# Value products of the cross layers in groups of eight slots instead of four

## The chip, the cores and the metric

The kernel runs on all eight cores of one Trainium2 chip. Each core computes four of the 32 sequences on its own; the weights and the mask go to every core. The metric is device microseconds of the slowest core for one execution. Engines are named as in the profile: PE (TensorE matmuls), PEld (its weight loads), DVE (VectorE), ACT (ScalarE), POOL (GpSimd), SP (the DMA queue's engine).

## What is computed

The reference is a two-layer gated block: cross-attention to a long context, a small graph of attention cells, cross-attention again with a mask over the keys, and a mixture of experts. The change touches only the two cross-attentions. Cut to what matters:

```python
# layer 0 (no mask); x: 32 x 100 x 128, ctx: 32 x 1444 x 128, 16 heads of 8
q = (x1 @ wq.T).reshape(b, n, HEADS, HEAD_DIM).transpose(0, 2, 1, 3)
k = (x2 @ wk.T).reshape(b, m, HEADS, HEAD_DIM).transpose(0, 2, 1, 3)
v = (x2 @ wv.T).reshape(b, m, HEADS, HEAD_DIM).transpose(0, 2, 1, 3)
dots = jnp.einsum('bhnd,bhmd->bhnm', q, k) * SCALE
attn = jax.nn.softmax(dots, axis=-1)
out = jnp.einsum('bhnm,bhmd->bhnd', attn, v)
out = out.transpose(0, 2, 1, 3).reshape(b, n, DIM)
return out @ wo.T + bo
# layer 1: the same with logits masked to -1e9 where mask is false
x = x + jnp.tanh(g_xattn[0]) * _L0_xattn_ref(_layernorm(x, axis=-1), ctx_1024, ...)
```

## The kernel before

Both cross layers are built by `cross_attention` (L432). A core works through its four sequences (batches b = lo to hi-1) in turns of 48 slots (SLOTS = 4 x 12). One slot is one chunk of 128 keys and four heads: `of_slot` (L586) maps slot i to half f of the heads, key chunk ch and first head pair.

Each engine has its own program, written in the same order of slots, and they meet at counting semaphores. In slot s of batch b:

- PE, `turn` (L799): `exp_piece` (L749) makes the scores of the slot in one of two PSUM banks `exp_ps`; in layer 1 a matmul with the mask comes first (L760), then two score matmuls (L764). It waits for the exponentials of two slots before (L757). Then, in some slots, `values` (L769) multiplies finished probabilities with the values. Then `max_piece` (L724) makes one piece of raw products, for the row maxima of 30 slots ahead, in one of three banks `max_ps` (L736). Other work stands behind these in fixed slots: `out_transpose`, `out_back`, `out_product` for the batch before, nine preparation steps `prep` for the batch after next in slots 1, 4, 7, 10, 14, 22, 26, 30, 34 (all batches of layer 0, the first two of layer 1), the next queries, and `turn_parts` (L739, L744) in slots 21 and 45, which places the maxima.
- ACT: `exponentials` (L900, L904) reads the score bank and writes one of eight probability buffers `probs`. It waits for `pv_mm`, so that the buffer has been read by the value products, and for the scores. Between them stand the copies of the preparation steps (L870 to L889), `place_max` (L891, L895) in slots 21 and 45 and the copy of the summed outputs `out_sums` (L907) in slot 1.
- DVE: the maxima (L973 with the mask, L976 without), the split of the maxima into parts (`split_max`, L978 to L995) in slots 18 and 42, the normalisation and the split of the next queries, the division of the outputs.

`values(n, w)` sums over the keys of GROUP slots. It stands behind the scores of slot GROUP*w + GROUP + 1, one slot after the group is complete, and the last group of a batch in slot 1 of the next; after the last batch it stands alone (L857). A group takes two slots at a time; each pair of slots has four matmuls that write four strips of 32 partitions of one PSUM bank `o_ps`, with 18 weight columns each. The trace shows each of these fp32 matmuls as two rows. The counter `pv_mm` goes up by one for each group, VALUES = SLOTS // GROUP to a batch.

What sets the order around the change is thus written out by hand: `values_at` (L541) gives the slots of the groups, and PE runs everything in that order.

Of the kernel before, what the change touches and what calls it, by code (L numbers as in the profile page):

```python
# [9 lines left out]
ACT = mybir.ActivationFunctionType  # L10
# [4 lines left out]
B, S, D = 32 // CORES, 100, 128  # L15
SK = 1444
P = 128
# [9 lines left out]
def chunk_keys(c):  # L27
    return P if c < CH - 1 else LASTK
# [195 lines left out]
def after(eng, sem, value):  # L224

    if not isinstance(value, int) or value > 0:
        eng.wait_ge(sem, value)
# [204 lines left out]
def cross_attention(nc, ctx, sh, A, layer, xs, following):  # L432
# [3 lines left out]
    SCALE = float(XD) ** -0.5  # L436
# [6 lines left out]
    SLOTS, HALF = 4 * CH, 2 * CH  # L443
    SPLIT_SLOT, PLACE = HALF - 6, HALF - 3
    PREP = 9
    LEAST = -3e38
    LEAD = 6

    c = ExitStack()
    with c:  # L450
        def sb(name, shape, dt=F32):
            return c.enter_context(nc.sbuf_tensor(f"x{layer}_{name}", shape, dt))
# [9 lines left out]
        max_parts = sb("max_parts", [S, XH, len(COLS)])  # L462
        top, rest = sb("top", [S, XH]), sb("rest", [S, 2, XH])
        parts = sb("parts", [S, PAIRS, 3, 2], BF16)
        probs = [sb(f"probs{r}", [P, 4 * S]) for r in range(8)]
        oT = sb("oT", [P, 4 * S])
        rden, o_n, o_nT = sb("rden", [S, XH]), sb("o_n", [S, D]), sb("o_nT", [D, S])
        bo = None if masked else sb("bo", [S, D])
# [4 lines left out]
        def bank(name):  # L473
            return c.enter_context(nc.psum_tensor(f"x{layer}_{name}", [P, 512], F32))

        max_ps = [bank(f"max_ps{r}") for r in range(3)]
        exp_ps = [bank(f"exp_ps{r}") for r in range(2)]
# [57 lines left out]
        def runs(b):  # L535
            return b >= lo

        GROUP = 4
        VALUES = SLOTS // GROUP

        def values_at(b, s):  # L541

            if s % GROUP != 1:
                return []
            if s == 1:
                return [(b - 1, VALUES - 1)] if b > lo else []
            return [(b, (s - GROUP - 1) // GROUP)]

        SUMS = 1

        def maxima_at(b, s):

            t = (b - lo) * SLOTS + s
            if t < -LEAD:
                of_half = MAXES // 2
                pieces = [k for k in range(of_half) if k * (HALF - LEAD) // of_half == t + HALF]
            else:
                pieces = [t + LEAD + MAXES // 2]
            return [(lo + k // MAXES, k % MAXES) for k in pieces if k < B * MAXES]
# [26 lines left out]
        def of_slot(i):  # L586

            f, s = i // HALF, i % HALF
            return f, s // 2, 4 * f + 2 * (s % 2)

        with nc.Block() as block:
# [90 lines left out]
            def _(pe):  # L682
# [86 lines left out]
                def values(n, w):  # L769

                    pe.wait_ge(xs.exp_out, n * SLOTS + GROUP * (w + 1))
                    if w == 0:
                        after(pe, xs.o_out, n)
                    for i in range(GROUP * w, GROUP * (w + 1), 2):
                        f, ch, pair0 = of_slot(i)
                        for tile in range(4):
                            pair, t = pair0 + tile, tile % 2
                            mm = nc.tensor.matmul(o_ps[32 * tile:32 * tile + 2 * (XD + 1), f * 2 * S:(f + 1) * 2 * S],  # L778
                                                  v[n % 3][:, ch, 2 * pair:2 * pair + 2, :].rearrange("k h d -> k (h d)"),
                                                  probs[(i + tile // 2) % (2 * GROUP)][:, t * 2 * S:(t + 1) * 2 * S],  # L780
                                                  start=(ch == 0 and f == 0), stop=(ch == CH - 1), skip_group_check=True)
                    mm.then_inc(xs.pv_mm, 1)

# [71 lines left out]
                for b in range(lo - 1, hi):  # L855
                    turn(b)
                values(hi - 1, VALUES - 1)  # L857
                out_transpose(hi - 1)
                out_back(hi - 1)
# [3 lines left out]
            def _(act):  # L863
# [35 lines left out]

                def exponentials(n, i):  # L900
                    k = chunk_keys(of_slot(i)[1])
                    after(act, xs.pv_mm, (n * SLOTS + i) // GROUP - 1)
                    act.wait_ge(xs.exp_mm, n * SLOTS + i + 1)
                    nc.scalar.activation(probs[i % (2 * GROUP)][0:k, :], exp_ps[i % 2][0:k, 0:4 * S], ACT.Exp, scale=SCALE  # L904
                                         ).then_inc(xs.exp_out, 1)

                def out_sums(n):  # L907
# [1347 lines left out]
def build_program(nc, A, out):  # L2255
    nc.disable_value_cache = True
    with ExitStack() as ctx:
        sh = shared(nc, ctx)
        mw = MoeWeights(nc, ctx, ctx, sh)
        with ExitStack() as held:  # L2260
            xs = Cross(nc, ctx, held, sh)
            with ExitStack() as weights:
                cw = CellWeights(nc, ctx, weights, sh)
                cross_attention(nc, ctx, sh, A, 0, xs, cw)
                cell_ffn(nc, ctx, sh, cw, xs)
            cross_attention(nc, ctx, sh, A, 1, xs, mw)
        moe_ffn(nc, ctx, sh, A, mw)
        stored = ctx.enter_context(nc.semaphore("stored"))
        with nc.Block() as block:
            @block.sync  # L2270
            def _(sp):
                sp.dma_start(out.rearrange("b s d -> s b d"), sh.x[:, :, :]).then_inc(stored, 16)
                sp.wait_ge(stored, 16)
# [21 lines left out]
```

## Time and profile before

| what | value |
|---|---|
| median of 3 runs | 702.79 us (702.15 to 737.27) |
| the profiled execution | 701.21 us |
| its span on the slowest core (core 4) | 699.5 us |
| spans of the eight cores | 691.8 to 699.5 us |
| PE busy in the span | 617.6 us, 88% |
| DVE busy | 462.5 us, 66% |
| ACT busy | 392.7 us, 56% |
| stretch of layer 0 on core 4 | about 60 to 232 us |
| stretch of layer 1 on core 4 | about 400 to 577 us |

The busy time of PE is modelled: matmuls are pipelined, each row shows its whole passage, and rows overlap. What an instruction holds of PE is read from the starts of the rows, not from their lengths. The times of the timeline are us from the span's start, on core 4. A row of the timeline merges instructions of one kind that follow each other; the number behind x counts them, and what stands in brackets is the idle time of the engine before it and what ended that.

### The profile page before, as it was taken

How to read it: one execution, taken by the hardware profiler on the slowest of the kernel's cores; microseconds unless marked ns; L12 is line 12 of the kernel's file. 1: busy time of each engine (PE TensorE's matmuls, PEld its weight loads, DVE VectorE, ACT ScalarE, POOL GpSimd, SP SyncE). 2: the span in 40 equal slices, each digit the busy share in tenths (PEclk: the TensorE clock that was granted, in tenths of full speed). 3: DMA queues.
4: the chain of work that ended last, by engine and by line, in shares of the span. 5: the costliest groups of instructions: out<-in, count | busy, mean ns of one | idle time of the engine just before them, and what ended most of it. 6: DMA issues, size and time to landing. Idle time of an engine off the chain costs nothing. (4 is left out here: it accounts for less than half of the span.)

```text
span 699.5 us, 14459 instructions; the slowest of 8 cores (691.8 to 699.5 us)
## 1 busy us (share of the span) xinstructions
PE 617.6 (88%) x5125; PEld 373.7 (53%) x5125; DVE 462.5 (66%) x1366; ACT 392.7 (56%) x1005; POOL 139.2 (20%) x197
## 2 busy tenths in 40 slices
PE   5569999999998699999955899999999987996996
PEld 3324455555554466666631355556555545654875
DVE  4458878778783388888886777787777705554122
ACT  3403767677677377777730265666666653873341
POOL 3210101101011177677630010010000005400000
PEclk9856999999999899999975599999999996996999
DMA  5999478397596600000002113905900007000000
GB/s 133 160 200 122 79 137 113 91 113 161 135 122 124 76 3 1 1 2 1 2 1 70 27 43 98 119 5 129 119 2 1 3 1 217 24 2 0 1 1 12
DMA packets 32791, 46.37 MB, mean 66 GB/s; under 512 B 12350, under 2 KB 19654, under 8 KB 32720
## 3 DMA queue, kind: packets, MB, share of 16 engines
q1 hardware_dynamic: 30760, 44.67, 36.6%
q10 hardware_dynamic: 1960, 0.79, 0.8%
q8 instruction: 41, 0.67, 0.5%
q14 instruction: 30, 0.25, 0.2%
HBM read 34.74 MB, written 10.31 MB: 64 GB/s over the span
## 5 line engine op out<-in xcount | busy, mean ns | idle before, releaser
L904 ACT ACTIVATE x_probs<-x_exp_ps 128x400 f32<-128x400 f32 (+1 forms) x384 | 183.9, 505 | 97.2 <-PE x_exp_ps L764 90.8
L736 PE MATMUL x_max_ps<-x_k_st,x_q_st 96*100 96x512 bf16 (+1 forms) x384 | 158.5, 425 | 21.9 <-DMA x_q_st<-x_q_dram 16.5
L973 DVE CUSTOM_DVE_ANT_0 x_piece_masked<-x_max_ps,x_mask_q 100x512 bf16<-100x512 f32 (+1 forms) x192 | 118.9, 657 | 39.0 <-PE x_max_ps L736 36.0
L976 DVE TENSOR_REDUCE x_max_parts<-x_max_ps 100x1 f32<-100x512 f32 (+1 forms) x192 | 115.6, 653 | 34.2 <-PE x_max_ps L736 31.9
L764 PE MATMUL x_exp_ps<-x_q_st,x_k_st 102*128 102x200 bf16 (+1 forms) x768 | 130.4, 253 | 7.4 <-ACT x_probs L904 5.4
L764 PEld LDWEIGHTS x_exp_ps<-x_q_st,x_k_st 102*128 102x128 bf16 (+1 forms) x768 | 70.3, 100 | 65.1 <-ACT x_probs L904 21.1
L736 PEld LDWEIGHTS x_max_ps<-x_k_st,x_q_st 96*100 96x100 bf16 x384 | 49.8, 130 | 76.8 <-DVE x_max_parts L976 23.6
L778 PE MATMUL x_o_ps<-x_probs,x_v 128*18 128x200 f32 x1536 | 84.4, 336 | 1.6 <-ACT x_probs L904 1.6
L760 PE MATMUL x_exp_ps<-x_mask_k,ident_bf 128*128 128x400 bf16 x192 | 65.7, 342 | 3.7 <-ACT x_probs L904 3.7
L648 POOL TENSOR_TENSOR x_k_parts<-x_k_rest,x_k_parts 128x512 bf16<-128x512 f32 (+1 forms) x24 | 26.3, 1102 | 155.1 <-ACT x_k_parts L889 155.1
L895 ACT ACTIVATE x_q_st<-x_misc,row_side 6x400 bf16<-6x400 f32 x32 | 17.1, 580 | 64.5 <-PE x_misc L744 64.5
L1470 ACT ACTIVATE cell_probs<-cell_s_ps,cell_neg_top 100x100 f32<-100x100 f32 x192 | 50.7, 355 | 0.2 <-DVE cell_neg_top L1521 0.2
L778 PEld LDWEIGHTS x_o_ps<-x_probs,x_v 128*18 128x18 f32 x1536 | 35.6, 97 | 27.8 <-issue 15.4
L1344 POOL TENSOR_TENSOR cell_probs<-cell_probs,cell_sums 100x400 f32<-100x400 f32 x48 | 41.0, 854 | 34.4 <-DVE cell_sums L1528 34.4
L1353 POOL TENSOR_TENSOR cell_k_bd<-cell_kT,head 128x400 f32<-128x400 f32 x48 | 41.0, 855 | 4.7 <-ACT cell_kT L1496 4.7
L1379 PE MATMUL cell_s_ps<-cell_k_bd,cell_qT 128*100 128x400 f32 x96 | 41.0, 509 | 0.0
L1521 DVE TENSOR_REDUCE cell_neg_top<-cell_s_ps 100x4 f32<-100x400 f32 x48 | 27.6, 575 | 14.4 <-PE cell_s_ps L1379 14.4
L2234 DVE SCALAR_TENSOR_TENSOR moe_xi<-moe_t_ps,moe_gate,moe_xi 100x128 f32<-100x128 f32 x32 | 9.0, 344 | 40.1 <-PE moe_t_ps L2010 40.1
L760 PEld LDWEIGHTS x_exp_ps<-x_mask_k,ident_bf 128*128 128x128 bf16 x192 | 20.0, 104 | 23.1 <-ACT x_probs L904 13.8
L74 POOL TENSOR_TENSOR moe_ln_rstd<-moe_ln_var,minus_half 100x2 f32<-100x2 f32 x6 | 4.2, 700 | 137.2 <-DVE moe_ln_var L96 137.2
L74 POOL TENSOR_TENSOR x_ln_rstd<-x_ln_var,minus_half 100x1 f32<-100x1 f32 x8 | 4.4, 551 | 132.0 <-DVE x_ln_var L96 131.9
L1477 ACT COPY cell_probsT<-cell_t_ps 100x400 f32<-100x400 f32 x48 | 23.7, 493 | 11.2 <-PE cell_t_ps L1387 9.0
(253 smaller groups left out, 972.7 us busy)
## 6 DMA issues: line engine op xcount, KB each, us to landing
x_k_st<-x_k_dram SPq DMA_DIRECT2D x42, 361.0 KB, 13.4
x_k_dram<-x_k_parts SPq DMA_DIRECT2D x24, 361.0 KB, 5.6
x_ctx_raw<-in_ctx SPq DMA_DIRECT2D x8, 704.0 KB
x_k_st<-x_k_dram SPq DMA_DIRECT2D x12, 180.5 KB, 8.7
x_q_st<-x_q_dram SPq DMA_DIRECT2D x42, 50.0 KB, 2.3
moe_w<-in_L_ffn_w SPq DMA_DIRECT2D x1, 2048.0 KB, 10.2
x_q_dram<-x_q_par SPq DMA_DIRECT2D x7, 150.0 KB, 2.2
cell_Wq<-in_L_ffn_Wq SPq DMA_DIRECT2D x1, 384.0 KB
```

What stands on the lines that cost most here:

```text
L736: nc.tensor.matmul(max_ps[i % 3][0:S, 0:w], q_st[r][0:SPLIT, h // 2, (h % 2) * S:(h % 2) * S + S], k_st[r][0:SPLIT, h // 2, c0:c0 + w], st ...
L760: nc.tensor.matmul(out.rearrange("k (h q) -> k h q", h=4), sh.ident_bf[:, 0:k], mask_k[:, ch, :].unsqueeze(1).to_broadcast([P, 4, S]), sta ...
L764: mm = nc.tensor.matmul(out[:, t * 2 * S:(t + 1) * 2 * S], k_st[r][0:FOLD, pair0 + t, ch * P:ch * P + k], q_st[r][0:FOLD, pair0 + t, :], s ...
L778: mm = nc.tensor.matmul(o_ps[32 * tile:32 * tile + 2 * (XD + 1), f * 2 * S:(f + 1) * 2 * S], v[n % 3][:, ch, 2 * pair:2 * pair + 2, :].rea ...
L904: nc.scalar.activation(probs[i % (2 * GROUP)][0:k, :], exp_ps[i % 2][0:k, 0:4 * S], ACT.Exp, scale=SCALE).then_inc(xs.exp_out, 1)
L973: nc.vector.tensor_tensor_reduce(piece_masked[:, i % 2, 0:w], piece, mask_q[:, c0:c0 + w], 1.0, LEAST, ALU.add, ALU.max, max_parts[:, h, j ...
L976: nc.vector.tensor_reduce(max_parts[:, h, j:j + 1], piece, AX_X, ALU.max).then_inc(xs.max_out, 1)
L1344: nc.gpsimd.tensor_tensor(p, p, sums[u % RING][:, :].unsqueeze(2).to_broadcast([S, PART, S]), ALU.mult).then_inc(norm_done, 1)
L1353: nc.gpsimd.tensor_tensor(k_bd[m % 2][:, h0:h0 + PART, :], kT[m % 2][:, :].unsqueeze(1).to_broadcast([D, PART, S]), sh.head8[:, h0:h0 + PA ...
L1379: nc.tensor.matmul(s_ps[u % 2][0:S, 0:PART * S], qT[m % 2][:, :], k_bd[m % 2][:, PART * i:PART * i + PART, :].rearrange("d h k -> d (h k)" ...
L1470: ins = nc.scalar.activation(probs[u % RING][:, h, :], s_ps[u % 2][0:S, h * S:h * S + S], ACT.Exp, bias=neg_top[u % 2][:, h:h + 1], scale=1.0)
L1521: nc.vector.tensor_reduce(neg_top[u % 2][:, :], s_ps[u % 2][0:S, 0:PART * S].rearrange("q (h k) -> q h k", h=PART), AX_X, ALU.max, negate= ...
```

## The change

The value products are made for eight slots at a time instead of four. `GROUP` goes from 4 to 8, so a batch has six groups, in slots 9, 17, 25, 33, 41 and slot 1 of the next batch, in place of twelve in slots 5, 9, 13 and so on. The probability buffers go from eight to twelve, numbered by slot modulo 12 in place of modulo 2 x GROUP. The exponential of a slot waits until the group that read its buffer twelve slots earlier is done. Each matmul is the same as before, and there are as many.

```diff
+    PROBS = 12
...
-        probs = [sb(f"probs{r}", [P, 4 * S]) for r in range(8)]
+        probs = [sb(f"probs{r}", [P, 4 * S]) for r in range(PROBS)]
...
-        GROUP = 4
+        GROUP = 8
...
-                                                  probs[(i + tile // 2) % (2 * GROUP)][:, t * 2 * S:(t + 1) * 2 * S],
+                                                  probs[(i + tile // 2) % PROBS][:, t * 2 * S:(t + 1) * 2 * S],
...
-                    after(act, xs.pv_mm, (n * SLOTS + i) // GROUP - 1)
+                    after(act, xs.pv_mm, (n * SLOTS + i - PROBS) // GROUP + 1)
                     act.wait_ge(xs.exp_mm, n * SLOTS + i + 1)
-                    nc.scalar.activation(probs[i % (2 * GROUP)][0:k, :], exp_ps[i % 2][0:k, 0:4 * S], ACT.Exp, scale=SCALE
+                    nc.scalar.activation(probs[i % PROBS][0:k, :], exp_ps[i % 2][0:k, 0:4 * S], ACT.Exp, scale=SCALE
```

The lines of the changed kernel are one higher from L448 on, so the scores are L765 there, the value products L779 and the pieces for the maxima L737.

PE, layer 0, a batch's slots 36 to 41, before. `x_exp_ps` are the scores, `x_max_ps` the pieces for the maxima, `x_o_ps` the value products of a group:

```order
L736 MATMUL x_max_ps<-x_k_st,x_q_st 100x512
L764 MATMUL x_exp_ps<-x_q_st,x_k_st 128x200 x2
L778 MATMUL x_o_ps<-x_probs,x_v 18x200 x8
L736 MATMUL x_max_ps<-x_k_st,x_q_st 100x512
L764 MATMUL x_exp_ps<-x_q_st,x_k_st 128x200 x2
L736 MATMUL x_max_ps<-x_k_st,x_q_st 100x420
L764 MATMUL x_exp_ps<-x_q_st,x_k_st 128x200 x2
L736 MATMUL x_max_ps<-x_k_st,x_q_st 100x512
L764 MATMUL x_exp_ps<-x_q_st,x_k_st 128x200 x2
L736 MATMUL x_max_ps<-x_k_st,x_q_st 100x512
L764 MATMUL x_exp_ps<-x_q_st,x_k_st 128x200 x2
L778 MATMUL x_o_ps<-x_probs,x_v 18x200 x8
```

The same slots on PE now:

```order
L737 MATMUL x_max_ps<-x_k_st,x_q_st 100x512
L765 MATMUL x_exp_ps<-x_q_st,x_k_st 128x200 x2
L737 MATMUL x_max_ps<-x_k_st,x_q_st 100x512
L765 MATMUL x_exp_ps<-x_q_st,x_k_st 128x200 x2
L737 MATMUL x_max_ps<-x_k_st,x_q_st 100x420
L765 MATMUL x_exp_ps<-x_q_st,x_k_st 128x200 x2
L737 MATMUL x_max_ps<-x_k_st,x_q_st 100x512
L765 MATMUL x_exp_ps<-x_q_st,x_k_st 128x200 x2
L737 MATMUL x_max_ps<-x_k_st,x_q_st 100x512
L765 MATMUL x_exp_ps<-x_q_st,x_k_st 128x200 x2
L779 MATMUL x_o_ps<-x_probs,x_v 18x200 x16
L737 MATMUL x_max_ps<-x_k_st,x_q_st 100x420
```

The eight matmuls of the group at slot 37 moved into the group at slot 41, which has sixteen; scores and pieces for the maxima follow each other in between.

PE, layer 0, around slot 45 of a batch, where the maxima are placed (`x_misc<-ident_bf,x_parts`), before:

```order
L736 MATMUL x_max_ps<-x_k_st,x_q_st 100x512
L764 MATMUL x_exp_ps<-x_q_st,x_k_st 128x200 x2
L736 MATMUL x_max_ps<-x_k_st,x_q_st 100x420
L764 MATMUL x_exp_ps<-x_q_st,x_k_st 128x200 x2
L778 MATMUL x_o_ps<-x_probs,x_v 18x200 x8
L736 MATMUL x_max_ps<-x_k_st,x_q_st 100x512
L744 MATMUL x_misc<-ident_bf,x_parts 6x100 x4
L764 MATMUL x_exp_ps<-x_q_st,x_k_st 36x200 x2
```

The same place on PE now:

```order
L737 MATMUL x_max_ps<-x_k_st,x_q_st 100x512
L765 MATMUL x_exp_ps<-x_q_st,x_k_st 128x200 x2
L737 MATMUL x_max_ps<-x_k_st,x_q_st 100x420
L765 MATMUL x_exp_ps<-x_q_st,x_k_st 128x200 x2
L737 MATMUL x_max_ps<-x_k_st,x_q_st 100x512
L745 MATMUL x_misc<-ident_bf,x_parts 6x100 x4
L765 MATMUL x_exp_ps<-x_q_st,x_k_st 36x200 x2
```

No group stands ahead of the placing matmuls in slot 45, nor in slot 21, which is built alike.

## Rows read from the trace of the kernel before

**Rows 1.** Busy time by stretch: layer 0 and layer 1, steady (columns in the first line).
```profile
core 4: us, PE busy (x) PEld busy (x) DVE busy (x) ACT busy (x) POOL busy (x), PEclk, DMA share, GB/s
150.00:200.00 50.00, 48.40 (x482) 28.05 (x475) 39.94 (x85) 35.71 (x79) 3.30 (x3) 1.00 0.78 140
500.00:550.00 50.00, 49.57 (x491) 26.97 (x490) 39.06 (x140) 31.23 (x63) 0.00 (x0) 1.00 0.12 19
```

**Rows 2.** Waits of the whole span: us in total, times, longest.
```profile
ACT x_probs L904 <- PE x_exp_ps L764: 90.8, 140, 1.6
...
PEld x_exp_ps L764 <- ACT x_probs L904: 21.1, 55, 1.0
```

**Rows 3.** Timeline, PE, one value group of layer 0: start, us, instruction (narrow windows).
```profile
160.03 0.34 PE L764 MATMUL x_exp_ps<-x_q_st,x_k_st 102*128 102x200 bf16 x2
...
160.13 0.25 PE L764 MATMUL x_exp_ps<-x_q_st,x_k_st 102*128 102x200 bf16 x1
160.31 0.36 PE L778 MATMUL x_o_ps<-x_probs,x_v 128*18 128x200 f32 x4
...
160.49 0.52 PE L778 MATMUL x_o_ps<-x_probs,x_v 128*18 128x200 f32 x8
...
161.11 0.42 PE L736 MATMUL x_max_ps<-x_k_st,x_q_st 96*100 96x512 bf16 x1
```

**Rows 4.** Timeline, PE and ACT, layer 0, batch 3, slots 33 to 41.
```profile
178.38 0.88 PE L778 MATMUL x_o_ps<-x_probs,x_v 128*18 128x200 f32 x16
...
182.22 0.87 PE L778 MATMUL x_o_ps<-x_probs,x_v 128*18 128x200 f32 x16
182.30 0.89 ACT L904 ACTIVATE x_probs<-x_exp_ps 128x400 f32<-128x400 f32 x2
...
183.28 0.34 PE L764 MATMUL x_exp_ps<-x_q_st,x_k_st 102*128 102x200 bf16 x2
...
183.71 1.90 ACT L904 ACTIVATE x_probs<-x_exp_ps 128x400 f32<-128x400 f32 x4 [0.52 <-PE x_exp_ps L764]
...
184.27 0.34 PE L764 MATMUL x_exp_ps<-x_q_st,x_k_st 102*128 102x200 bf16 x2
...
184.94 0.87 PE L778 MATMUL x_o_ps<-x_probs,x_v 128*18 128x200 f32 x16
```

**Rows 5.** Timeline, PE and ACT, layer 1, slots 37 to 41, nothing prepared.
```profile
486.00 0.88 PE L778 MATMUL x_o_ps<-x_probs,x_v 128*18 128x200 f32 x16
...
487.06 0.33 PE L760 MATMUL x_exp_ps<-x_mask_k,ident_bf 128*128 128x400 bf16 x1
...
487.66 2.24 ACT L904 ACTIVATE x_probs<-x_exp_ps 128x400 f32<-128x400 f32 x4 [0.86 <-PE x_exp_ps L764]
...
488.22 0.34 PE L760 MATMUL x_exp_ps<-x_mask_k,ident_bf 128*128 128x400 bf16 x1
...
488.80 0.33 PE L760 MATMUL x_exp_ps<-x_mask_k,ident_bf 128*128 128x400 bf16 x1
...
489.24 0.87 PE L778 MATMUL x_o_ps<-x_probs,x_v 128*18 128x200 f32 x16
```

**Rows 6.** Timeline, PE and DVE, layer 1, batch 2, slots 17 to 25.
```profile
465.28 0.38 PE L736 MATMUL x_max_ps<-x_k_st,x_q_st 96*100 96x420 bf16 x1
...
469.36 0.69 DVE L973 CUSTOM_DVE_ANT_0 x_piece_masked<-x_max_ps,x_mask_q 100x512 bf16<-100x512 f32 x1 [0.25 <-DVE x_parts L995]
469.39 0.34 PE L744 MATMUL x_misc<-ident_bf,x_parts 100*6 100x100 bf16 x4
...
472.70 0.42 PE L736 MATMUL x_max_ps<-x_k_st,x_q_st 96*100 96x512 bf16 x1 [0.36 <-DVE x_max_parts L973]
...
473.40 0.88 PE L778 MATMUL x_o_ps<-x_probs,x_v 128*18 128x200 f32 x16
```

**Rows 7.** Timeline, PE, the last groups of layer 1.
```profile
569.73 0.88 PE L778 MATMUL x_o_ps<-x_probs,x_v 128*18 128x200 f32 x16
...
574.92 0.87 PE L778 MATMUL x_o_ps<-x_probs,x_v 128*18 128x200 f32 x16 [0.69 <-ACT x_probs L904]
```

## Prediction

> **What bounds the kernel now.** I read the busy times by stretch first, then the waits, then the timeline slot by slot. In steady stretches of both cross layers TensorE is busy for 48.4 and 49.6 of 50 us at full granted clock, VectorE for 40 and 39, ScalarE for 36 and 31 [rows 1]. That looks like TensorE alone. The waits say it is closer: ScalarE's exponentials wait 90.8 us for TensorE's scores, but TensorE's weight loads for the scores also wait 21.1 us for ScalarE [rows 2]. The reader is to see a ring of two engines: two score banks let TensorE run at most two slots ahead of the exponentials, and everything on TensorE stands in one row, so a value group stops the scores while it runs.
>
> **What a group costs, and what merging two saves.** The last score matmuls start 0.10 us apart (160.03, 160.13); the value rows start 0.18 after that (160.31); they go in rounds of four side by side, one round each 0.174 us (160.31, 160.49); four rounds put the next full-width matmul at 161.11, 0.28 after the last round's start, where a round's pitch would be 0.17 [rows 3]. So a switch in costs about 0.09 and a switch out about 0.11 us: 0.20 per group. A group of four slots holds TensorE 0.80 us, one of eight 0.80 + 4 x 0.174 = 1.50. The 96 groups (1536 value rows, 16 each) become 48. Were TensorE the only bound, the gain would be 48 x 0.20 = 9.6 us.
>
> TensorEngine Tiling (the Trainium skill, Key Properties) says that changing the tiling mode drains the engine; the 0.20 us per group agrees [rows 3], and by that rule alone the sum would be the 9.6 us.
>
> **What the merging costs.** The work of the removed group goes into the next but none of it comes free: that group is 0.70 us longer, and everything behind it on TensorE starts 0.70 later than before, until the place of the removed group, where 0.90 (0.80 and the switch) comes back, if TensorE has its next operands by then. I followed the slots for the kinds of stretch from one long group to the next (slots 1, 9, 17, 25, 33, 41; 24 stretches in a layer, 48 in all).
>
> Layer 0, slots 33 to 41. Before: groups at 178.38, 182.22, 184.94, so 6.56 us [rows 4]. After: the slots to 37 shift by 0.70, and ScalarE's exponentials 36 and 37, held back by a preparation step and its copies, start at 183.00 and 183.47 (182.30 + 0.70, + 0.47). No group stands at slot 37, so TensorE is ready for scores 38 soon after 182.22 + 0.70 = 182.92, but their bank comes free only with exponential 36: 0.56 after its start, as 183.71 to 184.27 shows. Scores 38 start at 183.56 (exponential at 184.00), scores 39 at 183.98 (184.47), scores 40 at 184.56, scores 41 at 184.98, and the group 0.27 later at 185.25 instead of 184.94: 0.31 slower. The removed group had filled a wait that existed anyway. Slots 25 to 33 have the same make-up, a preparation step in the middle and its copies between the exponentials; eight stretches at +0.31: **+2.5 us**.
>
> Layer 1 where nothing is prepared. Before: one cycle of four slots is 486.00 to 489.24, 3.24 us, so 6.48 for two [rows 5]. TensorE is slower here, since each slot adds the mask: exponential at 487.66, scores two slots on at 488.22 (0.56), its exponential 0.60 later (487.06 to 487.66), so the ring turns in 1.16 us for two slots, 0.58 each. After: 1.50 for the group; the fourth scores start 2.00 after a group's end as now (486.80 to 488.80), four more slots take 4 x 0.58 = 2.32, and 0.44 passes from a slot's mask matmul to the group's start (488.80 to 489.24): 6.26, a gain of 0.22. Six such stretches (batches 3 and 4, before the maxima run out): **-1.3 us**.
>
> Slots 17 to 25 of the batches that also build the next queries (two in each layer). Here VectorE's chain sets the pace: its split of the maxima ends just before 469.36, the placing matmul follows at 469.39, and TensorE then waits for VectorE at 472.70, before the group at 473.40 [rows 6]. From the maximum product behind slot 17's group (465.28) to 473.40 it is 8.12. After: slot 17's group is 0.70 longer, VectorE starts 0.70 later with the same work, minus a little that it now finds ready, and the group taken away at slot 21 is not on this path. I take +0.58 each: **+2.3 us**.
>
> The ends of the layers. Before, the group of slot 41 starts at 569.73, one follows in slot 45, and the last, which waits 0.69 for ScalarE, starts at 574.92 [rows 7]. After: the long group ends at 571.23, ScalarE works six exponentials in the ring (0.60 to the first, 1.16 for each two, 0.47 between two that stand ready: last start 571.23 + 0.60 + 2 x 1.16 + 0.47 = 574.62, done 0.5 later), and the last group starts near 575.2 with 1.50 to go instead of 0.80: about 0.9 later, in both layers: **+1.8 us**.
>
> The first stretch of each layer only loses a group, with nothing longer ahead of it; of 0.90 I take 0.70: **-1.4 us**.
>
> The other 26 stretches are mixes: preparation early in them, where a late shift is nearly made good, or a split of maxima without queries, where ScalarE's two placing copies stand behind the exponentials. Their bounds are the two nearest kinds, -0.22 [rows 5] and +0.31 [rows 4], whose middle is +0.05; as eleven of them also place maxima, which leans toward the +0.58 of [rows 6], I take +0.1: **+2.6 us**, with -5.7 and +8.1 as ends.
>
> The new wait costs nothing: the exponential of slot 12 waits for the group at slot 9, which precedes slot 12's scores on TensorE anyway, three slots of slack as before. Nothing behind that wait on ScalarE moves for it. SP and POOL queues are untouched; the copy of the summed outputs still follows slot 1's group, 0.70 later, which is counted in the stretch.
>
> Sum: 2.5 - 1.3 + 2.3 + 1.8 - 1.4 + 2.6 = **+6.5 us** on the profiled execution's 701.2 us, of which 699.5 are its span and 1.7 lie around it unchanged: 707.7. The median of the runs shown is 702.8, 1.6 above that execution, so 709.3; I forecast **709 us**, about 0.9% slower. 2% either way, 14 us, is what a measurement here can tell from no change.
>
> **Rivals.**
> *Only the switches count.* TensorE is near 99% busy in layer 1 [rows 1], and waits of the scores for ScalarE are short in any one cycle. Then 9.6 us come off: 702.8 - 9.6 = 693 us. Against it: ScalarE's 90.8 us of waits are slack that a longer group only enlarges, and the ring of 0.56 + 0.43 us in layer 0 is longer than TensorE's work for two slots without a group [rows 4]. It decides where scores find their bank free in the run of eight slots. This is the case that ends faster.
> TensorEngine Tiling (the Trainium skill, Key Properties) speaks for this rival; by its drain alone the time would be 693.
>
> *They cancel.* If the 26 mixed stretches behave like layer 1's plain ones, -5.7 in place of +2.6, the sum is -1.8: 701 us. For it: TensorE's extra work in these (transposes, output products) gives ScalarE time to catch up. Against: much of that work comes before ScalarE's copies, as in slots 33 to 41.
>
> *Everything mixed goes like layer 0's worst.* +8.1 in place of +2.6, and +0.58 instead of +0.31 at the eleven of them that place maxima (11 x 0.27 = 3.0): sum +15, 718 us. For it: ScalarE and VectorE lose 0.70 us of overlap at each long group. Against: VectorE has 10 us to spare in each 50 [rows 1].
>
> **Chances.** Forecast (704 to 713): 0.50. Cancelling (698 to 704): 0.25. Switches alone (687 to 698): 0.17. Worst (713 to 722): 0.08. The low end of the forecast's own bounds is 701, its high end 718; to leave out no more than 2 in 10 the range goes to 696 below, into the third case, and to 714 above. Faster by over 2% (below 688.7) is the lowest part of the third case: 0.03. Slower by over 2% (above 716.9) is the upper part of the last: 0.05. Within: 0.92.
>
> **What the profile after should show.** 48 groups of 32 value rows, each holding TensorE 1.50 us. In layer 0's slots 33 to 41, 6.8 to 6.9 us between groups with a wait of scores for the exponentials after slot 37; in layer 1's plain stretches about 6.26 in place of 6.48; slots 17 to 25 with queries about 0.6 longer. The waits of the scores for ScalarE should grow from 21.1 us [rows 2] to 30 or more. The forecast is wrong if those stretches shorten by 0.2 each in layer 0 too, or if a long group runs at another pitch than 0.174 us a round.

## The result, and the profile after

The changed kernel takes 718.45 us (median of 4 runs, 715.25 to 763.9), the kernel before 702.47 beside it: ratio 1.0225, 95% interval 1.020 to 1.025, slower by some 16 us; that it is over 2%, the interval does not quite settle. One run on each side fell in a slower state of the chip (763.9 and 737.27 us) and is not in the ratio. Forecast were 709 us and a range to 714. The direction was right, the size was not.

Where the time lies, as a mean over the eight cores of the profiled executions. "Layer" is the stretch from the start of its first exponential to the start of its last copy of the summed outputs, read from each core's ACT timeline; in brackets the part of it at the lower level of the granted clock (1.2 GHz), twice the length times one less the PEclk.

| stretch, us | before | after | difference |
|---|---|---|---|
| up to layer 0 | 57.8 | 57.3 | -0.5 |
| layer 0 | 169.9 (4.0) | 180.1 (15.6) | +10.2 |
| between the layers | 165.2 (46.9) | 165.3 (46.8) | +0.1 |
| layer 1 | 178.8 (4.7) | 180.4 (4.9) | +1.6 |
| after layer 1 | 123.4 (29.1) | 125.5 (35.2) | +2.1 |
| span, mean of the cores | 695.0 | 708.5 | +13.5 |

Layer 0 on core 0 after, as an example (timeline of ACT: start, us, instruction; in brackets the idle time before it and what ended it): 235.30 - 56.74 = 178.6.

```profile
56.74 0.50 ACT L905 ACTIVATE x_probs<-x_exp_ps 128x400 f32<-128x400 f32 x1 [0.64 <-PE x_exp_ps L765]
...
235.30 0.49 ACT L910 COPY x_oT<-x_o_ps 128x400 f32<-128x400 f32 x1 [2.99 <-PE x_o_ps L779]
```

Where TensorE's clock stays full, the slots went much as worked out. The timeline of PE on core 0, layer 0, batch 3, slots 33 to 41, answers to [rows 4]:

```profile
176.47 1.55 PE L779 MATMUL x_o_ps<-x_probs,x_v 128*18 128x200 f32 x32
177.95 0.42 PE L737 MATMUL x_max_ps<-x_k_st,x_q_st 96*100 96x512 bf16 x1
...
181.62 0.34 PE L765 MATMUL x_exp_ps<-x_q_st,x_k_st 102*128 102x200 bf16 x2 [0.35 <-ACT x_probs L905]
...
183.29 1.55 PE L779 MATMUL x_o_ps<-x_probs,x_v 128*18 128x200 f32 x32
```

A long group holds TensorE for 1.48 us (176.47 to 177.95), then the scores wait for ScalarE, and the stretch takes 6.82 us where it took 6.56. In layer 1 a plain stretch (core 0, slots 25 to 33 of batch 3, then the last two groups, which answer to [rows 5, 7]) takes 6.27 us, where it took 6.43 on this core before (the forecast had 6.26 for 6.48), and the last groups stand 5.38 apart for 5.19:

```profile
527.02 1.56 PE L779 MATMUL x_o_ps<-x_probs,x_v 128*18 128x200 f32 x32
...
533.29 1.55 PE L779 MATMUL x_o_ps<-x_probs,x_v 128*18 128x200 f32 x32
...
572.59 1.55 PE L779 MATMUL x_o_ps<-x_probs,x_v 128*18 128x200 f32 x32
...
577.97 1.55 PE L779 MATMUL x_o_ps<-x_probs,x_v 128*18 128x200 f32 x32 [0.65 <-ACT x_probs L905]
```

What the forecast does not hold is the granted clock inside layer 0. Core 4 after, busy time by stretch (columns us, then busy us and count of PE, PEld, DVE, ACT, POOL, then PEclk, DMA share, GB/s), and the same place in its timeline of PE, slot 45 of batch 1 to slot 1 of batch 2:

```profile
100.00:104.00 4.00, 2.86 (x20) 1.31 (x19) 3.69 (x12) 3.05 (x7) 0.00 (x0) 1.00 1.06 114
104.00:108.00 4.00, 4.00 (x40) 2.22 (x39) 1.33 (x3) 1.39 (x3) 0.00 (x0) 0.57 1.03 114
```

```profile
100.44 0.38 PE L737 MATMUL x_max_ps<-x_k_st,x_q_st 96*100 96x512 bf16 x1
101.48 0.34 PE L745 MATMUL x_misc<-ident_bf,x_parts 100*6 100x100 bf16 x4 [0.66 <-DVEq L997]
...
103.59 0.33 PE L765 MATMUL x_exp_ps<-x_q_st,x_k_st 102*128 102x200 bf16 x2 [0.32 <-ACT x_probs L905]
...
104.25 2.79 PE L779 MATMUL x_o_ps<-x_probs,x_v 128*18 128x200 f32 x32
```

TensorE had work for 2.86 of 4 us, then the clock fell to its lower level and the next long group took 2.79 us instead of 1.55. Here is the same slot 45 in the kernel before, core 4:

```profile
101.61 0.88 PE L778 MATMUL x_o_ps<-x_probs,x_v 128*18 128x200 f32 x16
102.41 0.42 PE L736 MATMUL x_max_ps<-x_k_st,x_q_st 96*100 96x512 bf16 x1
102.76 0.34 PE L744 MATMUL x_misc<-ident_bf,x_parts 100*6 100x100 bf16 x4
```

VectorE splits the maxima in six short steps, here from 101.25 to 102.4. The group of slot 45 ran just then, so the placing matmul (L744, now L745) followed without a wait. The change took away the groups of slots 21 and 45, and the wait lies open. Waits of PE in 106 to 190 us of core 3, whose clock is full there in both kernels (us, times, longest); before, then after:

```profile
PEld x_exp_ps L764 <- ACT x_probs L904: 8.2, 24, 0.7
PEld x_max_ps L736 <- DVE x_max_parts L976: 7.2, 22, 0.8
...
PEld x_misc L744 <- DVEq L996: 1.1, 4, 0.4
```

```profile
PEld x_exp_ps L765 <- ACT x_probs L905: 12.2, 33, 0.7
...
PEld x_max_ps L737 <- DVE x_max_parts L977: 2.6, 7, 0.8
PE x_misc L745 <- DVEq L997: 2.3, 3, 1.0
```

Two waits grew: of the scores for ScalarE by 4.0, and of the placing matmuls for VectorE, whose matmuls did not wait at all before (only their weight load, 1.1). The wait of the pieces for VectorE's maxima shrank by 4.6. Over the whole span of core 5 the scores' weight loads wait 29.6 us for ScalarE where [rows 2] have 21.1.

The clock's price can be estimated from the eight cores after, which stood at the lower level for 11 to 24 us of layer 0: the layer is 0.46 us longer for each such us (straight line through the eight, residual 0.4, error of the slope 0.05). The 11.6 us that came on top thus cost 5.3; 4.9 of layer 0's 10.2 are there at full clock.

Only about half of these 11.6 us lie where the split maxima are waited for: about 6 before the last placing of maxima in layer 0, and 5.5 behind it, in the last batch, where no split is left. There the waits that went ahead of the falls are those of the scores for ScalarE, as on core 3 after:

```profile
229.83 0.73 PE L765 MATMUL x_exp_ps<-x_q_st,x_k_st 102*128 102x200 bf16 x4 [0.57 <-ACT x_probs L905]
230.83 0.91 PE L765 MATMUL x_exp_ps<-x_q_st,x_k_st 102*128 102x200 bf16 x4 [0.27 <-ACT x_probs L905]
231.66 2.87 PE L779 MATMUL x_o_ps<-x_probs,x_v 128*18 128x200 f32 x32
```

The +2.1 after layer 1 are two cores: 5 and 7 stand at the lower level for 51 us there, the others for 28 to 33. Core 5 is the slowest of all, so this shows in the time.

### The profile page after: what moved, and what is told of

It reads as the page before. It is cut to its first block and busy times, and to the rows that moved or that the text cites. A ratio compares the mean times of both kernels' runs of the same rounds, so it can differ in the third digit from the quotient of the medians.

```text
span 715.7 us, 14455 instructions; the slowest of 8 cores (703.4 to 715.7 us)
## 1 busy us (share of the span) xinstructions
PE 625.4 (87%) x5125; PEld 384.2 (54%) x5125; DVE 459.6 (64%) x1366; ACT 392.3 (55%) x1005; POOL 138.9 (19%) x197
## 5 line engine op out<-in xcount | busy, mean ns | idle before, releaser
L737 PE MATMUL x_max_ps<-x_k_st,x_q_st 96*100 96x512 bf16 (+1 forms) x384 | 157.7, 423 | 19.9 <-DMA x_q_st<-x_q_dram 13.5
L765 PE MATMUL x_exp_ps<-x_q_st,x_k_st 102*128 102x200 bf16 (+1 forms) x768 | 132.0, 255 | 10.2 <-ACT x_probs L905 7.8
L765 PEld LDWEIGHTS x_exp_ps<-x_q_st,x_k_st 102*128 102x128 bf16 (+1 forms) x768 | 68.9, 100 | 71.0 <-ACT x_probs L905 29.6
L737 PEld LDWEIGHTS x_max_ps<-x_k_st,x_q_st 96*100 96x100 bf16 x384 | 50.2, 131 | 61.7 <-issue 18.4
L779 PE MATMUL x_o_ps<-x_probs,x_v 128*18 128x200 f32 x1536 | 76.8, 341 | 1.3 <-ACT x_probs L905 1.3
L779 PEld LDWEIGHTS x_o_ps<-x_probs,x_v 128*18 128x18 f32 x1536 | 41.0, 99 | 25.7 <-issue 8.2
L896 ACT ACTIVATE x_q_st<-x_misc,row_side 6x400 bf16<-6x400 f32 x32 | 17.1, 579 | 57.3 <-PE x_misc L745 57.3
L1478 ACT COPY cell_probsT<-cell_t_ps 100x400 f32<-100x400 f32 x48 | 23.7, 493 | 11.6 <-PE cell_t_ps L1388 9.4
L2011 PEld LDWEIGHTS moe_t_ps<-moe_w,moe_act_h 128*100 128x100 f32 x256 | 28.8, 167 | 2.2 <-issue 1.2
```

The source lines that it names most:

```text
L737: nc.tensor.matmul(max_ps[i % 3][0:S, 0:w], q_st[r][0:SPLIT, h // 2, (h % 2) * S:(h % 2) * S + S], k_st[r][0:SPLIT, h // 2, c0:c0 + w], st ...
L765: mm = nc.tensor.matmul(out[:, t * 2 * S:(t + 1) * 2 * S], k_st[r][0:FOLD, pair0 + t, ch * P:ch * P + k], q_st[r][0:FOLD, pair0 + t, :], s ...
L2011: ins = nc.tensor.matmul(y_ps[e % 2][0:S, b * D:b * D + D], act_h[(e % 2) * FT + t][:, b * S:b * S + S], w2[:, e, t, :], start=(t == 0), s ...
```

## The experiments

Theory A, at first: the long group holds back the scores in the ring of two banks, and these waits let the clock fall. Rivals: the buffers or the changed wait cost the time; only the switches count; VectorE's maxima are what is held back. Theory B came after the eighth run: a group of four is worth the wait that it fills, and the change emptied the wrong places. All results in one table, with the layers as above, means over the cores (of e15 over cores 0 to 3 alone, since cores 4 to 7 were granted 0.81 of the clock for 149 to 183 us of layer 0 in its profiled execution):

| kernel | ratio to before, 95% | layer 0 (at 1.2 GHz) | layer 1 |
|---|---|---|---|
| before | | 169.9 (4.0) | 178.8 |
| after | 1.0225, 1.020 to 1.025 | 180.1 (15.6) | 180.4 |
| e1_four_twelve | 0.9997, 0.998 to 1.001 | 170.0 (4.5) | 178.7 |
| e2_eight_in_layer0 | 1.0123, 1.009 to 1.016 | 179.4 (14.1) | 178.8 |
| e3_eight_in_layer1 | 1.0047, 1.002 to 1.008 | 169.8 (3.7) | 179.9 |
| e4_six_everywhere | 1.0048, 1.002 to 1.007 | 173.1 (4.3) | 178.8 |
| e5_eight_filled | 1.0202, 1.014 to 1.026 | 178.9 (5.0) | 179.6 |
| e6_eight_maxima_first | 1.0197, 1.013 to 1.026 | 180.8 (17.2) | 180.9 |
| e7_four_half_exp | 0.9876, 0.981 to 0.994 | 164.0 (3.7) | 174.1 |
| e8_eight_half_exp | 1.0015, 0.997 to 1.006 | 173.8 (17.4) | 175.0 |
| e9_eight_staggered | 1.0132, 1.010 to 1.016 | 175.9 (5.7) | 180.0 |
| e10_staggered_half_exp | 0.9988, 0.996 to 1.002 | 170.7 (7.3) | 174.2 |
| e11_four_late | 1.0133, 1.011 to 1.016 | 176.6 (8.2) | 179.0 |
| e12_eight_with_cover | 1.0059, 1.004 to 1.008 | 172.8 (5.0) | 178.4 |
| e13_two_merges | 1.0222, 1.018 to 1.027 | 178.1 (16.1) | 180.7 |
| e14_cover_in_layer1 | 1.0008, 0.998 to 1.003 | 170.7 (4.3) | 178.4 |
| e15_two_merges_earlier | 1.0114, 1.005 to 1.017 | 176.4 (15.0) | 178.9 |
| e16_cover_moved_45 | 1.0026, 0.9995 to 1.006 | 172.8 (6.7) | 178.2 |
| e17_cover_moved_41 | 1.0102, 1.003 to 1.017 | 172.8 (3.7) | 181.4 |

**Which part of the change, which layer.** e1, e2, e3, e4:

```diff
-        GROUP = 8
+        GROUP = 4    # e1; e2: 8 in layer 0, 4 in layer 1; e3: 4 and 8; e4: 6
```

> Groups of four slots as before, but with the twelve probability buffers and the wait that goes with them. Theory A (the longer value group holds back the scores of the two-bank ring between TensorE and ScalarE, and the holes that this makes on TensorE let its granted clock fall inside layer 0): the buffers and the wait cost nothing, 702 us within 3, no half clock between the first and the last value group of either layer. Rival (the buffers or the changed wait cost the time): 715 or more, with half clock in layer 0 as after the whole change.

> Groups of eight slots in layer 0 alone, of four in layer 1, twelve buffers in both. Theory A: nearly the whole loss is here, 711 to 716 us; layer 0 from the first to the last value group takes 170 us or more on each core (161.7 before on the profiled core), with 5 us or more of half clock in it. Rival (each switch to value rows saves time wherever it falls, and layer 1's ends and prepared stretches carry the loss): under 703. Whether cores 5 and 7 show a half-clock piece of over 30 us in the MoE stage: they do if that hangs on layer 0's delay, and not if it was chance.

> Groups of eight slots in layer 1 alone, of four in layer 0, twelve buffers in both. Theory A: layer 1's slots gain and lose about alike and its end costs 0.9 us, so 702 to 706 us, with no half clock inside either layer. Rival (the loss is in the rows of a group of 32 themselves, whatever stands around them): half of the whole loss, 708 to 711. If the long half-clock piece of the MoE stage comes with layer 1's end, it shows here on some cores and the run is 708 or more.

> Groups of six slots in both layers, with twelve buffers: 24 value rows in a row, 1.2 us. Theory A: TensorE is held for 0.4 us longer than with four slots but once less in three, the scores of one slot more wait; about 704 to 710 us, and the half clock inside layer 0 is between none (four slots) and 5.7 to 19.5 us a core (eight). Rival (only the count of switches counts): faster than before, 696 to 700 us.

The buffers and the wait cost nothing. Eights in layer 0 alone cost 9.5 us there, eights in layer 1 alone 1.1. In the time these are 1.2% and 0.5% of the 2.25%; the rest neither shows alone. The long piece at the lower clock after layer 1 did not follow layer 0's delay: in the profiled executions e2 has none, e3 one of 30.7 us, on core 7. Groups of six cost 3.2 us in layer 0 with hardly more time at the lower clock. So the rivals of the buffers and of the switches fall.

**Is it the clock, is it VectorE, is it ScalarE.** e5 gives TensorE products to do where it would wait, e6 issues the maxima ahead of the group:

```diff
+    def fill(k):    # e5; into unused columns of the bank of the sums
+        for _ in range(k):
+            nc.tensor.matmul(o_ps[0:S, 4 * S:5 * S], sh.ident[0:S, 0:S], sh.ident[0:S, 0:S], start=False, stop=True, ...)
...
+                        if runs(b) and layer == 0 and b == hi - 1 and s > 25 and s % GROUP != 1:
+                            fill(1 + s % 2)
...
+                            if layer == 0 and runs(b):
+                                fill(3)
                             turn_parts(*placed_at(b, s))
```

```diff
+                        for n, i in maxima_at(b, s):    # e6
+                            max_piece(n, i)
                         if runs(b):
                             for n, i in values_at(b, s):
                                 values(n, i)
-                        for n, i in maxima_at(b, s):
-                            max_piece(n, i)
```

> The whole change, and in layer 0 TensorE is given extra 100 by 100 products into unused columns of the bank of the sums: three ahead of each wait for the split maxima, and one or two ahead of the scores in the last batch from slot 26 on, where no maxima stand between. Nothing of the reference's work is left out. Theory A (half of layer 0's loss is the granted clock, which falls after stretches in which TensorE waits between groups): the half clock inside layer 0 goes from 5.7 to 19.5 us a core to under 3.4 us, the first-to-last value group of layer 0 from 170.3 to 176.5 us to 167 to 169, and the time from 718 to 711 to 714. Rival (the clock falls for another reason, such as the long rows themselves): the half clock stays, and the extra products make it 718 to 722.

> The whole change, with a slot's maximum product issued ahead of its value group and not behind it. Theory A as first put (the scores for ScalarE are what the group holds back): the maxima move by one product of 0.22 us, the scores do not, so nothing is gained, 717 to 720. Rival (VectorE's reductions of the maxima are held back by the group, and TensorE then waits for them): one reduction more lies under each group, up to 0.4 us in each of the 22 groups of layer 0, so 710 to 714.

Core 4 in 75 to 225 us, busy time by stretch; after, then e5:

```profile
75.00:225.00 150.00, 135.72 (x1279) 77.84 (x1281) 110.13 (x242) 99.15 (x218) 11.88 (x12) 0.95 0.66 114
```

```profile
75.00:225.00 150.00, 139.46 (x1392) 85.26 (x1392) 112.03 (x253) 100.52 (x222) 13.18 (x14) 1.00 0.70 117
```

In e5 seven of eight cores stand at full clock there, and layer 0 has 5.0 us at the lower level for 15.6: that TensorE's idle time brings the clock down is shown. The time did not come back, and my 711 to 714 missed: at 0.46 the 10.6 us less at the lower level are worth 4.8, and layer 0 is 1.2 us shorter, so the extra products seem to cost the other 3.6 (an estimate by difference). e6 gained nothing, so an earlier maximum product is no cure.

e7 and e8 halve the exponentials, whose rows then take 0.34 us instead of 0.50; the value products read that half for both tiles:

```diff
-    nc.scalar.activation(probs[i % PROBS][0:k, :], exp_ps[i % 2][0:k, 0:4 * S], ...
+    nc.scalar.activation(probs[i % PROBS][0:k, 0:2 * S], exp_ps[i % 2][0:k, 0:2 * S], ...
```

> Groups of four with twelve buffers; ScalarE's exponentials take the first 200 of the 400 columns alone, and the value products read those for both tiles (this leaves out half of the exponentials). The measure for the next one. Both theories: ScalarE's 192 exponentials are 0.2 us shorter each, TensorE is what is left, 685 to 699 us.

> The same half exponentials with groups of eight (this leaves out half of the exponentials). Theory A (ScalarE starves behind the two score banks): with ScalarE short of work the groups cost nothing there and each switch saved counts, so no more than 3 us above the kernel with groups of four and the half exponentials, or below it. Rival (VectorE's maxima, or the group itself, carry the loss): 8 us or more above it.

Eights still lose 9.8 us of layer 0 against fours. Theory A fell here as the whole account: the scores' wait for ScalarE grows by 3.4 us from e7 to e8 (core 3, whole span: 16.3 to 19.7) where it grew by 7.5 with all exponentials (21.0 to 28.5), and the loss is about as large as before. The wait is not gone in e8, so the two runs do not clear it of a part. The place of slots 21 and 45 shown above then suggested theory B.

**Which places.** From here on the groups of a batch are given by a list of their ends, each taken one slot after its end as before:

```diff
-        GROUP = 8
+        def cut(n):
+            return (4, 12, 20, 28, 36, 44, 48)    # e9 and, with half exponentials, e10
# e11: 4, 8, ..., 48, each group taken 3 slots after its end; sums copied at slot 3, turned at 6
# e12: 8, 16, 20, 24, 32, 40, 44, 48
# e13: 4, 8, 12, 16, 24, 28, 32, 36, 40, 48
# e14: fours in layer 0, e12's list in layer 1
# e15: 4, 8, 12, 20, 24, 28, 32, 36, 44, 48
```

> Long groups, put so that one falls at slot 21 and one at 45 of each batch: 4, 8, 8, 8, 8, 8, 4 slots, taken at slots 5, 13, 21, 29, 37, 45 and 1 of the next batch; twelve buffers. Theory B (new: beside the scores, the change took away the groups at slots 21 and 45, under which VectorE's chain for the split maxima lay; TensorE now waits there with nothing to do, and the clock falls behind these waits): TensorE's waits for the split maxima in layer 0 are gone again, layer 0 from its first exponential to its last copied sums goes from 180.1 us (mean over the cores) to 172 to 175, with half clock only in its last batch, and the time to 705 to 710. Theory A (the scores held back by 32 rows are all): five long groups a batch for six, five sixths of the loss stay, 714 or more.

> The same staggered groups with half exponentials (this leaves out half of the exponentials). Theory B with the scores as the second part: both causes are out of the way, layer 0 goes from 173.8 us (groups of eight, half exponentials) to 165 to 168, against 164.0 with groups of four and half exponentials. Theory A: ScalarE is short of work in both, so the stagger does nothing, 172 or more.

> Groups of four, twelve buffers, each taken two slots later (slots 7, 11, 15, 19, 23, ...), with the copy of the sums and the turn behind it two slots later as well. No long rows anywhere, but no group at slots 21 and 45. Theory B: TensorE waits 0.4 to 0.7 us for the split maxima 7 times in layer 0 and up to 8 in layer 1, where it waited 0.4 before at most; layer 0 takes 172 to 174 us for 170.0, the time 704 to 709, and the granted clock may fall in the middle of layer 0. Theory A: no row is longer, 702 within 2.

> Groups of 8, 8, 4, 4, 8, 8, 4, 4 slots, so at slots 9, 17, 21, 25, 33, 41, 45 and 1: the long groups where they were, and the groups at 21 and 45 back, with the short ones at the batch's end. Theory B: layer 0 172 to 175 us, no half clock in the middle of it, 704 to 709. Theory A: four long groups a batch for six, two thirds of the loss stay, 711 to 713.

e11 has no long group at all and loses 6.7 us of layer 0, more than forecast: place alone can cost that much. e12 keeps the groups at 21 and 45, merges elsewhere and loses 2.9. In e9 and e10 the split no longer waits, but they miss the times forecast by 1 to 3 us in layer 0; both left slots 9, 17, 25, 33 and 41 empty instead (for slot 17 see e17). Waits of e12, core 3, 106 to 190 us, to be read against the two fences above:

```profile
PEld x_exp_ps L770 <- ACT x_probs L911: 12.7, 35, 0.7
...
PEld x_misc L750 <- DVEq L1003: 1.1, 4, 0.4
```

The scores wait for ScalarE as long as after the whole change, and yet 7 of the 10 us are back: this wait, whose growth the forecast named as a sign of its mechanism, says little of the time.

> Groups of four with two of eight in each batch: slots 17 to 24 taken at 25 and slots 41 to 48 taken at 1 of the next batch, so that the groups at slots 21 and 45 alone are gone (4, 4, 4, 4, 8, 4, 4, 4, 4, 8). The mirror of the kernel that kept these two and merged elsewhere. Theory B: most of layer 0's loss is here, 175 to 178 us from the first exponential to the last copied sums (170.0 with fours, 180.1 with eights), with half clock in the middle of it on several cores, and 709 to 714 us. Theory A: two long groups of six, a third of the loss, 173 us, 705 to 707.

> Groups of four in layer 0, and in layer 1 groups at slots 9, 17, 21, 25, 33, 41, 45 and 1 (8, 8, 4, 4, 8, 8, 4, 4). Theory B: layer 0 as before, layer 1 178.4 us as in the kernel with this cut in both layers (178.8 before), so 701 to 703, no difference that can be measured. If the plain stretches of layer 1 gain what was forecast for them (0.2 us each) and nothing is lost elsewhere, 700 to 701.

e13, waits of core 3 in 106 to 190 us (the first 3.4 us of them at the lower clock), then core 4, PE and busy time by stretch, around slot 21:

```profile
PEld x_exp_ps L770 <- ACT x_probs L911: 8.3, 24, 0.7
...
PE x_misc L750 <- DVEq L1003: 2.4, 3, 1.0
```

```profile
119.00 0.38 PE L742 MATMUL x_max_ps<-x_k_st,x_q_st 96*100 96x512 bf16 x1
120.40 0.34 PE L750 MATMUL x_misc<-ident_bf,x_parts 100*6 100x100 bf16 x4 [1.02 <-DVEq L1003]
...
121.43 1.47 PE L711 MATMUL x_prep_ps<-x_ctxT,cross_w 128*128 128x420 f32 x2
```

```profile
117.00:121.00 4.00, 2.81 (x20) 1.54 (x20) 3.20 (x12) 2.58 (x6) 1.16 (x1) 1.00 0.00 0
121.00:125.00 4.00, 3.84 (x16) 1.49 (x19) 3.81 (x9) 2.70 (x6) 0.00 (x0) 0.57 0.12 38
```

Here the scores wait for ScalarE as in the kernel before (8.3), the placing matmul waits as after the change (2.4), and in the time the whole loss is there: 1.0222 for 1.0225 (forecast were 709 to 714 us, it took 718), with layer 0 at 178.1 and 16.1 us of it at the lower clock. e12 and e13 are the change cut in two: every merge of the change is in exactly one of them. Their losses in layer 0 are 2.9 and 8.2 for 10.2 together; in layer 1 -0.4 and +1.9 for +1.6. e14 shows that what layer 1 gains (0.4 us) cannot be measured in the time.

> Again groups of four with two of eight in each batch, but merged the other way: slots 13 to 20 taken at 21 and slots 37 to 44 taken at 45 (4, 4, 4, 8, 4, 4, 4, 4, 8, 4), so that the groups at slots 17 and 41 are gone and those at 21 and 45 are there, long. As many long groups and switches as in the kernel with two merges. Theory B (the places 21 and 45, under which VectorE's chain lies, are what counts): layer 0 170 to 173 us from the first exponential to the last copied sums, no half clock in its middle, 702 to 706 us. Rival (two long groups near the split and the batch's end cost the same wherever they stand, or the wake of the long group delays the split): 176 us or more in layer 0 and 712 or more.

This one went against theory B as I had narrowed it. The groups at 21 and 45 are there and the split does not wait, yet layer 0 takes 176.4 us, the rival's figure, and the ratio lies half way. The trace shows another emptied place: at slot 17 of two batches TensorE waits 1.18 to 1.19 us for the queries, on all four cores, and the next group stands 2.0 us behind or more. Core 3:

```profile
75.08 0.47 PE L319 MATMUL x_misc<-x_xnT,cross_w 128*128 128x100 f32 x2 [1.19 <-DVE x_xnT L1011]
...
77.31 2.86 PE L785 MATMUL x_o_ps<-x_probs,x_v 128*18 128x200 f32 x32
```

The 176.4 us are not the merges' price alone, though. On cores 0 to 2 TensorE also waits 1.2 to 2.3 us for a DMA (`x_k_dram`) at about 75 to 78 us, a wait that one core of e1 and four of e14 have too, whose layer 0 has groups of four. Core 3 does not have it, and its layer 0 takes 173.1 us.

e16 and e17 take the long groups out and move two groups of four off their places:

```diff
-            return [(b, w) for w, e in enumerate(cut(b)) if e == s - 1]
+            return [(b, w) for w, e in enumerate(cut(b)) if e + (e in (20, 44)) == s - 1]    # e17: (16, 40)
```

> Groups of four and twelve buffers, as many groups as before; only those of slots 21 and 45 are issued one slot later, at 22 and 46, behind the wait for the split maxima and not ahead of it. No long group, no switch more or less. Theory B (a group is worth what wait it fills): TensorE waits 0.5 to 1.0 us for the split maxima at each of the 7 places of layer 0, layer 0 goes from 170.0 to 173 to 177 us, half clock shows in its middle on some cores, 705 to 712. Rival (the loss of the two merges came from their two long groups): layer 0 170 to 171, 701 to 704.

> The same with the groups of slots 17 and 41 one slot later, at 18 and 42, and those of 21 and 45 where they were. Theory B in its wider form (every place where TensorE waits for VectorE counts): the transposed tokens of the next queries are waited for at slot 17 in two batches of a layer, and the group then stands closer to the next one; layer 0 171 to 174, little or no half clock in its middle, 702 to 707. Rival (places do not count): 701 to 704.

Timeline of PE, e16 on core 3 at slot 21, then e17 on core 3 at slot 17:

```profile
120.93 0.34 PE L750 MATMUL x_misc<-ident_bf,x_parts 100*6 100x100 bf16 x4 [1.01 <-DVEq L1003]
121.20 0.35 PE L770 MATMUL x_exp_ps<-x_q_st,x_k_st 102*36 102x200 bf16 x2
121.47 0.88 PE L785 MATMUL x_o_ps<-x_probs,x_v 128*18 128x200 f32 x16
```

```profile
75.15 0.47 PE L319 MATMUL x_misc<-x_xnT,cross_w 128*128 128x100 f32 x2 [1.18 <-DVE x_xnT L1011]
75.45 0.34 PE L770 MATMUL x_exp_ps<-x_q_st,x_k_st 102*128 102x200 bf16 x2
75.72 0.88 PE L785 MATMUL x_o_ps<-x_probs,x_v 128*18 128x200 f32 x16
```

One slot's shift of two groups in a batch costs 2.8 us of layer 0, at either pair of places; in the time that is just not measured for e16, and for e17, with 2.6 us more in layer 1, it is. At slot 21 the open wait is as long as after the change (1.01), but a group follows at once, and the lower clock takes only 6.7 us of the layer instead of 16. The place alone is thus 2.8 at most (in e16 about 1.2 of it is clock, at 0.46); emptied places with a long stretch without value rows behind them (e13) are 8.2, and the difference is mostly clock. e17 shows that slot 17 is such a place too: TensorE waits 1.18 us for the queries there, 0.25 in e1. It is what e15, e9 and e10 had emptied. Where a group stands close behind this wait, as in e17 (0.57 us) and e4 (0.96), no core loses its clock there; in e15, with 2.2 us and more behind the first of the two waits, all four cores lose it there.

What stays open: how much of e15's 176.4 us the wait for the DMA made; which emptied place lets the clock fall in layer 0's last batch, where the whole change has 5.5 us at the lower level behind the last placing, e12 1.0 and e13 3.6; and the long spell at the lower clock after layer 1. In the profiled executions a piece of 30 us or more stands on two cores after, on one each of e3, e6, e9 and e13, all with merged groups in layer 1, though not in all such kernels (e12 and e14 have none). With fours there the longest piece is 13.7 or 17.1 us, only e7, with half the exponentials, has 23.9 on two cores. So the spell seems to go with layer 1's groups; whether the change makes it likelier, single executions do not settle.

## Why the prediction was off

- **A group at 1.50 us, 48 of them**: 1.48 to 1.49 at full clock. Held there. Groups at the lower clock took nearly twice as long, which is the other pitch that the text had named as a sign of being wrong.
- **Layer 0, slots 33 to 41, +0.31**: +0.26 (6.82). Held in three batches; in the fourth +0.52. Slots 25 to 33, taken as alike, went from -0.09 (two batches) over +0.27 to +0.48: the eight together +1.9 for +2.5. (By the text's own 0.56 scores 39 and 41 would start 0.05 later than it has them, and the stretch would be at +0.36.)
- **Layer 1's plain stretches at 6.26**: 6.26 and 6.27 in batch 3, 0.17 and 0.21 shorter than before. Held. That changing the tiling mode drains the engine, as the Trainium skill states (TensorEngine Tiling (Array Packing), Key Properties), agrees with the gain here, where nothing else stood in the removed group's place.
- **Slots 17 to 25 with queries, +0.58**: +0.15 in layer 0, +0.30 in layer 1, the four together +0.9 for +2.3. Right sign, too large.
- **The layers' ends, +0.9**: in layer 1 0.2 from start to start ([rows 7]: 5.19) and 0.7 for the longer group. Held. In layer 0 the last two groups ran wholly or mostly at the lower clock on six cores and took 2.5 to 2.9 us each; on cores 5 and 7 only the first of them did.
- **The 26 mixed stretches, +0.1**: in layer 0 slots 41 to 1 lost 0.47 in each of three batches, slots 17 to 25 without queries 0.26 in one and nothing in the other. All 26 add up to about +5 for +2.6 (medians of the cores at full clock). The term was half of what it had to be.
- **Scores wait 30 us or more for ScalarE**: 29.6 on the slowest core. It nearly came true and was no proof: e12 has this wait without most of the loss, e13 most of the loss without this wait.

At full clock the sum was of the right size: by its terms +5.0 in layer 0 and +1.4 in layer 1, measured 4.9 and 1.6. That was in part luck: the 26 mixed stretches were too small by about 2.4, the queries and slots 25 to 41 too large by 2.0 together.

The step that failed is that every stretch was priced from rows at a granted clock of 1.00 [rows 1], as if the clock could not depend on the change. Layer 0 lost 5.3 us more that way, about half of it in the last batch. Behind it stands a second one: that "the group taken away at slot 21 is not on this path". It was not on VectorE's path, but it was what TensorE did meanwhile. The text counted what the removed group gave back and what the longer one delayed, and did not ask at each of the six emptied places which wait the group had been hiding. The remaining 2.1 us came after layer 1, from two cores; the slowest core decides, so the time moved by more than the cores' mean. The rival "everything mixed goes like layer 0's worst" had 718 us and a chance of 0.08, but by another mechanism.

The Trainium skill points the same way. TensorE: Matmul & The Clock Gate (the Trainium skill, A second HAM failure mode: psum-queue depth-cycling) describes short idle times between groups of matmuls that let the clock swing; the rows of core 4 and e5 agree. The same page of the Trainium skill (HAM oscillation — how this bites in real kernels) prices a spell at the lower clock at half its length, an estimate of 5.8 us here. The rows give 0.46 of it, 5.3, which with an error of 0.05 does not differ from the half.

## What to carry to other kernels

On an engine that works in order, a piece of work is worth its own time plus the wait that it happens to fill. Before merging or moving one, list at each place that it leaves who is waited for next, and until when. Where the engine's granted clock follows its activity, ask also what stands around the new gap: with two such places in each batch of layer 0, open waits with work right behind them cost 2.8 us here, the same waits with a thin stretch behind them 8.2.

## What the runs showed of the hardware

TensorE's clock fell in a stretch where the engine is busy for nine tenths: 135.7 of 150 us on core 4 (75 to 225 us), with PEclk 0.95, against 140.8 at 1.00 before. The busy time alone does not tell it: core 0 after was busy for 133.9 us of the same stretch, at 1.00. Waits of 0.3 to 1.0 us between short pieces of work went ahead of the falls (1.19 in e15), while waits of 1.18 to 1.19 us with a value group 0.6 to 1.0 us behind them passed without one (e17, e4). A group of 32 value rows that takes 1.55 us at the full level took 2.79 to 2.88 at the lower one. Not one us of lower clock lay between the first and last value group of either layer in the kernel before, on any core.
